# Routed rows turned later in a round, tiles of sorted rows loaded with four buffers and stored one tile later

**Profile.** How to read it: one execution, slowest core, us unless ns; L and a number is a source line. 1 busy time by engine, 2 the same in 40 slices (tenths; PEclk the granted TensorE clock), 3 DMA queues, 4 the chain that set the end, 5 groups by cost and what they waited for, 6 DMA issues and landing times.

```text
span 1824.5 us, 42341 instructions
## 1 busy us (share of the span) xinstructions
PE 1574.2 (86%) x14338; PEld 1329.1 (73%) x14338; DVE 1185.4 (65%) x3178; ACT 711.1 (39%) x1487; POOL 541.4 (30%) x614
## 2 busy tenths in 40 slices
PE   3899999977898899998799999999999999866686
PEld 2566666645777689997688888888888888766665
DVE  5888888775557655556466666666666666545565
ACT  2566666642232225554333333333333333333322
POOL 3555666513113310000222222222222221311155
PEclk9999999999899899999899999999999999878798
DMA  7566666622001014433200111111111010034334
GB/s 190 126 127 126 127 126 125 129 59 67 24 24 36 34 36 141 147 125 117 76 27 22 34 32 32 32 32 32 32 32 32 30 32 23 18 115 123 115 109 145
DMA packets 149019, 137.41 MB, mean 75 GB/s; under 512 B 12987, under 2 KB 138612, under 8 KB 148509
## 3 DMA queue, kind: packets, MB, share of 16 engines
q1 hardware_dynamic: 138076, 106.38, 23.3%
q0 software_dynamic: 10816, 29.54, 5.1%
HBM read 64.69 MB, written 71.19 MB: 74 GB/s over the span
## 4 chain that ended last, share of the span: by engine, by line
PE 58%; DVE 18%; issue 8%; ACT 5%; DMA 4%; another core or an unknown queue 2%; SPq 1%; POOL 1%; DVEq 1%; ACTq 0%; POOLq 0%
PE bank L631 11%; PE bank L632 10%; PE bank L633 10%; PE bank L1142 5%; PE bank L1170 3%; PE bank L693 3%; DMA xg<-sorted_x 3%; PE bank L702 2%; PE bank L716 2%; PE bank L657 2%; PE bank L733 2%; DVE x L2444 1%; POOL yg_f L1885 1%; PE bank L720 1%
## 5 line engine op out<-in xcount | busy, mean ns | idle before, releaser
L1845 POOL TENSOR_TENSOR probs_b<-probs_b,rs_b 128x512 f32<-128x512 f32 x64 | 66.8, 1044 | 448.0 <-DVE rs_b L2692 447.6
L1618 ACT ACTIVATE probs_b<-probs_b 128x512 f32<-128x512 f32 x64 | 40.5, 632 | 375.4 <-DVE probs_b L2682 375.4
L631 PE MATMUL bank<-xT_b_hi,m_hi 128*128 128x256 f32 x512 | 153.0, 299 | 19.0 <-ACT qT L1578 12.1
L631 PE MATMUL bank<-n_hi,oT_b_hi 128*128 128x256 f32 x512 | 155.3, 303 | 1.8 <-DVE x L2518 1.8
L632 PE MATMUL bank<-n_hi,oT_b_lo 128*128 128x256 f32 x512 | 150.6, 294 | 0.0
L633 PE MATMUL bank<-n_lo,oT_b_hi 128*128 128x256 f32 x512 | 150.2, 293 | 0.0
L632 PE MATMUL bank<-xT_b_hi,m_lo 128*128 128x256 f32 x512 | 144.9, 283 | 0.0
L633 PE MATMUL bank<-xT_b_lo,m_hi 128*128 128x256 f32 x512 | 144.8, 283 | 0.0
L1826 POOL DMA_INDIRECT xn_b<-sorted_y,place_of x62 | 60.4, 975 | 235.1 <-DMA sorted_y<-ys 180.9
L1142 PEld LDWEIGHTS bank<-ctxT_b,qT 128*128 128x128 f32 x1024 | 124.9, 192 | 2.7
L1388 ACT ACTIVATE probs_a<-probs_a 128x512 f32<-128x512 f32 x128 | 80.6, 630 | 113.2 <-DVE probs_a L2010 112.8
(11 more groups left out here) (395 smaller groups left out, 4725.2 us busy)
## 6 DMA issues: line engine op xcount, KB each, us to landing
sorted_x<-zeros SPq DMA_DIRECT2D x16, 2112.0 KB, 14.1
xg<-sorted_x SPq DMA_DIRECT2D x71, 128.0 KB, 2.1
sorted_y<-ys SPq DMA_DIRECT2D x71, 128.0 KB, 1.9
xg<-sorted_x SPq DMA_DIRECT2D x31, 256.0 KB, 2.7
sorted_y<-ys SPq DMA_DIRECT2D x31, 256.0 KB, 2.1
w_raw<-in_w SPq DMA_DIRECT2D x16, 408.0 KB, 3.9
x<-in_x SPq DMA_DIRECT2D x4, 1024.0 KB, 8.2
cx_raw<-in_ctx SPq DMA_DIRECT2D x32, 128.0 KB, 2.7
```

Source lines behind the costliest of these rows:

```text
L631: pe.matmul(dst, lh, rh, start=start, stop=False, skip_group_check=True)
L1845: pool.tensor_tensor(probs_b[b], probs_b[b], rs_b[:, b, :].unsqueeze(2).broadcast_to([P, G1, S]), ALU.mult).then_inc(s["b_probs"], 1)
```

**Old kernel.**

| | us |
|---|---|
| median of 3 runs | 1806.91 (1802.8 to 1808.75) |
| the profiled execution | 1826.4, span 1824.5 |
| first to last transpose of routed rows | 966.5 to 1472.6 |
| first to last transpose of sorted tiles | 1601.2 to 1730.0 |
| store of the last sorted tile landed | 1740.5 |

**Computes.**

```python
x = x + jnp.tanh(g_xattn[1]) * _L1_xattn_ref(_layernorm(x, axis=-1), ctx_1024, mask_BxS2_bf1, L1_xattn_Wq, L1_xattn_Wk, L1_xattn_Wv, L1_xattn_Wo)
x = x + jnp.tanh(g_ffn[1]) * _L1_ffn_ref(_layernorm(x, axis=-1), L1_ffn_Wg1, L1_ffn_Wg2, L1_ffn_Wup, L1_ffn_bup, L1_ffn_Wdown, L1_ffn_bdown)
...
# _L1_ffn_ref: 8 experts of 128 hidden units, the two best of each token
logits = jnp.tanh(xt @ Wg1.T) @ Wg2.T
_, top_idx = jax.lax.top_k(logits, K)
top_logits = jnp.take_along_axis(logits, top_idx, axis=1)
top_scores = jax.nn.softmax(top_logits.astype(jnp.float32), axis=1).astype(logits.dtype)
rows = jnp.arange(T)[:, None]
scores = jnp.zeros_like(logits).at[rows, top_idx].set(top_scores)
up = jnp.einsum('td,ehd->teh', xt, Wup) + bup
h = jax.nn.silu(up)
down = jnp.einsum('teh,eoh->teo', h, Wdown) + bdown
out = jnp.einsum('te,teo->to', scores, down)
```

**Patch.**

- NX1 goes from 3 to 4: four input buffers for tiles of sorted rows; the layout of the region moves with it. Before the loop all four loads are queued, and the load of the down biases (bd1) no longer waits for the last residual. In the loop the store of tile j-3 instead of j-2 follows the load.
- GpSimd's stage also copies the tile's two bias vectors (bupst, bdst, four buffers each); ScalarE and VectorE read these and no longer load the expert's number into a register.
- norm_f of the rows moves from the end of the round before to behind norm1 in the round that uses them; turn_f moves from behind scores1(i, 0) to behind project1(1, 0); the copy xh_f moves behind expo(1).
- In the first layer, one subtraction of GpSimd (dn_lo) is split into four by expert.

```diff
--- before.py
+++ after.py
@@ -63,7 +63,7 @@
 BLOCKS1 = (NT - FIRST_DENSE) // FT
 R1 = 2 * P
 NJ1 = TOP * FIRST_DENSE * P // R1 + E - 1
-NX1, NH1, NY1, NG1 = 3, 3, 3, 3
+NX1, NH1, NY1, NG1, NB1 = 4, 3, 3, 3, 4
 W1P = 8
 MAGIC = 1.5 * 2.0 ** 23
 
@@ -281,15 +281,17 @@
 
         r = Region(wide)
         xg1 = [r.take(f"xg1_{n}", 2, D) for n in range(NX1)]
+        bd1 = r.take("bd1", E, D)
+        bdst = [r.take(f"bdst{n}", D) for n in range(NB1)]
+        up1 = [r.take(f"up1_{n}", 2, KT, P, dtype=FR) for n in range(2)]
         xgh1, xgl1 = zip(*(r.halves(f"xg1_T{n}", KT, R1) for n in range(2)))
+        assert r.at <= wide + 2 * H1 * D
         hs1 = [r.take(f"hs1_{n}", R1) for n in range(2)]
         hgh1, hgl1 = zip(*(r.halves(f"hg1_T{n}", R1) for n in range(NH1)))
         ys1 = [r.take(f"ys1_{n}", 2, D) for n in range(NY1)]
-        up1 = [r.take(f"up1_{n}", 2, KT, P, dtype=FR) for n in range(2)]
-        assert r.at <= wide + 2 * H1 * D
-        bd1 = r.take("bd1", E, D)
         yg_f = [r.take(f"yg_f{n}", TOP, D) for n in range(NG1)]
         assert r.at <= wide + 4 * H1 * D
+        bupst = w1.take("bupst", NB1)
 
 
         f0 = {}
@@ -582,16 +584,15 @@
             sp.wait_ge(s["b_q_ready"], START + NA * 8)
             for n in range(2):
                 sp.wait_ge(s[f"rows_moved{n}"], 16 * TOP * (FT * NF + FIRST_DENSE) // 2)
-            for j in range(NX1 - 1):
+            for j in range(NX1):
                 load_rows1(j)
-            sp.wait_ge(s["b_resid"], START + NA * 2)
             sp.dma_start(bd1.rearrange("p e n -> p (e n)"), a["bdown"][0:E, :].rearrange("e n -> (e n)").unsqueeze(0).broadcast_to([P, E * D])).then_inc(s["w1_loaded"], 16)
             sp.wait_ge(s["c_added"], NT)
-            for j in range(NJ1 + 2):
+            for j in range(1, NJ1 + 3):
                 if j + NX1 - 1 < NJ1:
                     load_rows1(j + NX1 - 1)
-                if j >= 2:
-                    store_rows1(j - 2)
+                if j >= 3:
+                    store_rows1(j - 3)
                 if j == 6:
                     sp.wait_ge(s["bd_cleared"], 1)
                     sp.dma_start(f1["bd_raw"][0:KC, :], a["bdown"]).then_inc(s["sel1_loaded"], 16)
@@ -1024,7 +1025,7 @@
 
             pe.wait_ge(s["g_table_ready"], 1)
             pe.wait_ge(s["g_act_ready"], NF * NS0)
-            pe.wait_ge(s["dn_lo"], 2)
+            pe.wait_ge(s["dn_lo"], E)
             expert_at(0)
             turn_x0(0)
             for j in range(NJ + 2):
@@ -1194,11 +1195,11 @@
                         step(i + 1, *args)
 
                 scores1(i, 0, route is not None or late or last)
-                if route is not None:
-                    turn_f(i, route)
                 rest(outputs1, 3)
                 rest(project1, 0, 1)
                 scores1(i, 1)
+                if route is not None:
+                    turn_f(i, route)
                 rest(project1, 1, 0)
                 scores1(i, 2)
                 ahead(turn_x1)
@@ -1628,12 +1629,12 @@
                 expo(0)
                 if not first:
                     oth(i - 1, 3)
-                if route is not None:
-                    xh_f(i)
                 if late:
                     act.wait_ge(s["g_counted"], NF + NR)
                     act.activation(dl1, dl1, ACT.Tanh, scale=0.5).then_inc(s["g_exp_ready"], 1)
                 expo(1)
+                if route is not None:
+                    xh_f(i)
                 act.wait_ge(s["b_cx_loaded"], i * 32 + 32)
                 act.wait_ge(s["b_o_psum"], START + i * 8)
                 act.activation(cx_hi, cx_raw, ACT.Copy).then_inc(s["b_cxh"], 1)
@@ -1672,14 +1673,15 @@
             def silu_x2(j):
 
                 n = NJ + j
-                e = act.value_load(exi1[0:1, j:j + 1], min_val=0, max_val=E - 1)
                 act.wait_ge(s["x_gu_psum"], n + 1)
+                act.wait_ge(s["w1_split"], W1P + j + 1)
+                e = slice(j % NB1, j % NB1 + 1)
                 if j >= 2:
                     act.wait_ge(s["x_hl_ready"], n - 1)
                 if j >= NH1:
                     act.wait_ge(s["x_y_psum"], n - NH1 + 1)
-                act.activation(hs1[j % 2], bank[2 + j % 2][:, 0:R1], ACT.Silu, bias=bup[:, ds(e, 1)]).then_inc(s["x_silu"], 1)
-                act.activation(hgh1[j % NH1], bank[2 + j % 2][:, 0:R1], ACT.Silu, bias=bup[:, ds(e, 1)]).then_inc(s["x_hh_ready"], 1)
+                act.activation(hs1[j % 2], bank[2 + j % 2][:, 0:R1], ACT.Silu, bias=bupst[:, e]).then_inc(s["x_silu"], 1)
+                act.activation(hgh1[j % NH1], bank[2 + j % 2][:, 0:R1], ACT.Silu, bias=bupst[:, e]).then_inc(s["x_hh_ready"], 1)
 
             act.wait_ge(s["g_table_ready"], 3)
             xh_x2(0)
@@ -1808,7 +1810,8 @@
                 if i in (4, 5):
                     h = i - 4
                     pool.wait_ge(s["dn_hi"], h + 1)
-                    pool.tensor_tensor(dn_lo[h], dn_raw[h], dn_hi[h], ALU.subtract).then_inc(s["dn_lo"], 1)
+                    for e in range(0, E, 2):
+                        pool.tensor_tensor(dn_lo[h][:, e:e + 2], dn_raw[h][:, e:e + 2], dn_hi[h][:, e:e + 2], ALU.subtract).then_inc(s["dn_lo"], 1)
 
             def gather(tile):
 
@@ -1863,8 +1866,14 @@
                 if j >= 2:
                     pool.wait_ge(s["x_gu_psum"], NJ + j - 1)
                 for n, w in enumerate((w1_hi, w1_lo)):
-                    m = pool.tensor_copy(up1[j % 2][:, n], ffn1_view(w)[0][:, :, ds(e * P, P)])
-                m.then_inc(s["w1_split"], 1)
+                    pool.tensor_copy(up1[j % 2][:, n], ffn1_view(w)[0][:, :, ds(e * P, P)])
+                if j == 0:
+                    pool.wait_ge(s["w1_loaded"], 16 * (H1 + 8) + 16)
+                if j >= NB1:
+                    pool.wait_ge(s["x_y_ready"], NJ + j - NB1 + 1)
+                    pool.wait_ge(s["x_hh_ready"], NJ + j - NB1 + 1)
+                pool.tensor_copy(bupst[:, j % NB1:j % NB1 + 1], bup[:, ds(e, 1)])
+                pool.tensor_copy(bdst[j % NB1], bd1[:, ds(e, 1), :].rearrange("p a n -> p (a n)")).then_inc(s["w1_split"], 1)
 
             for j in range(NJ1):
                 stage(j)
@@ -2560,8 +2569,7 @@
 
             def norm_f(r, parity, before):
 
-                if before is not None:
-                    ve.wait_ge(s[f"rows_moved{parity}"], 16 * TOP * FT * NF // 2 + 64 * before)
+                ve.wait_ge(s[f"rows_moved{parity}"], 16 * TOP * FT * NF // 2 + 64 * before)
                 normalise_b(g1["xn"][parity], r, 0)
                 ve.sem_inc(s["g_xn_ready"], 1)
 
@@ -2701,6 +2709,8 @@
                     resid1(i - 1, 0)
                 if not last:
                     norm1(i + 1)
+                if route is not None:
+                    norm_f(i - 2, route, i // 2 - 1)
                 centre(1)
                 weigh(0)
                 if route is not None:
@@ -2742,8 +2752,6 @@
                 if more:
                     add_tile(i * 2 + 5)
                     stats_b(i + 2)
-                    if not first:
-                        norm_f(i - 1, 0 if route is None else 1 - route, None if route is None else i // 2 - 1)
 
             xT_low1(0)
             mask_row(0)
@@ -2776,13 +2784,11 @@
 
             def y_x2(j):
 
-                e = ve.value_load(exi1[0:1, j:j + 1], min_val=0, max_val=E - 1)
                 ve.wait_ge(s["x_y_psum"], NJ + j + 1)
-                if j == 0:
-                    ve.wait_ge(s["w1_loaded"], 16 * (H1 + 8) + 16)
+                ve.wait_ge(s["w1_split"], W1P + j + 1)
                 ve.wait_ge(s[f"x_stored{j % NY1}"], 16 * (len(range(j % NY1, NJ, NY)) + j // NY1))
                 ve.tensor_tensor(ys1[j % NY1], bank[4 + j % 2][:, :].rearrange("p (t n) -> p t n", t=2),
-                                 bd1[:, ds(e, 1), :].broadcast_to([P, 2, D]), ALU.add).then_inc(s["x_y_ready"], 1)
+                                 bdst[j % NB1].unsqueeze(1).broadcast_to([P, 2, D]), ALU.add).then_inc(s["x_y_ready"], 1)
 
             def split_bias():
                 ve.wait_ge(s["sel1_loaded"], 48)
```

**Estimate beforehand.** Both affected stretches were taken as set by TensorE and what it waits for: VectorE's normalised rows in the rounds, loaded rows in the sorted tiles. 1806.9 - 33 - 40 = 1734 us; predicted 1735 us, range 1710 to 1762.

**Outcome.** The kernel now needs 3.0% less time.

| | before | after |
|---|---|---|
| median, us | 1807.82 (1802.8 to 1808.75) | 1753.09 (1747.8 to 1754.21) |
| ratio | | 0.9697, 95% interval 0.967 to 0.9724 |
| profiled execution, us | 1826.4 | 1754.08 |
| first scores of the rounds to first turn of sorted tiles | 883.2 to 1601.2 = 718.0 | 873.4 to 1589.0 = 715.6 |
| first turn of sorted tiles to issue of their last store | 1601.2 to 1738.4 = 137.2 | 1589.0 to 1672.8 = 83.8 |

The kernel is 54.7 us faster. In the two profiled executions almost all of it lies in the sorted tiles: 53.4 us there, 2.4 us in the rounds. The profiled execution of before was 19 us above the median of its kernel. The first scores start 10 us later in it than after the change, and its last stretch is 6.7 us longer; in the seven traces of the changed kernel and the experiments that stretch is 77.8 to 80.5 us.

What follows compares the result with a forecast made beforehand.

Steps and rivals of the forecast that it cites:

- The tile term: Sorted tiles: loads run ahead with a later store and fourth buffer, removing 40 of TensorE's 43.1 us wait for rows.
- The clock: Sorted tiles: the granted clock may rise from 0.82; no time was given for it.
- The round term: Twelve routed rounds: moving transposes to where input is ready saves 4.5 or 1 us by kind of round, 33 us.
- the wait that it expected at project1 in every second round: Routed rounds: VectorE starts over 3.3 us late at the loop's end, so project1 waits there every second round.
- The way to the other side: Tiles and rounds: GpSimd paces tiles at over 4.5 us and norm_f keeps TensorE waiting, 1813 us; slower given 0.02.
- The other half of the fear: Routed rounds: VectorE's norm_f ahead of centre(1) makes TensorE wait as long as before; part of the 1813 us case.
- The last stretch: The tail from 1738 us, gathers and dense blocks: only shifts.

**Why the direction was right, and the two terms wrong.**

**The main cause.** The kernel before takes 1807.8 us, the changed kernel 1753.1. Most of these 54.7 us, some 41, come from SyncE's queue, which no longer puts each load of sorted rows behind a store that waits for the sum of the tile only five before it. With three buffers and the early store put back alone, the ratio to the kernel before went from 0.9697 to 0.9927, 41 us of the gain; the tile stretch took 120.1 us in place of 83.8. The loop was: sum, store, register load of the row number, load, landing, transposes, next sum, 7.6 us for two tiles in that run and 8.6 in the kernel before. With seven tiles between sum and load instead of five, four tiles share such a trip, 2.2 us each at most (estimated, 8.6 / 4), which is under the 2.57 us that a tile takes, so it no longer sets the pace. TensorE's wait for rows to land was 43.1 us before, 34.9 us with the old queue put back, and 2.2 us with the change. The rest is the copied biases (8.8 us in the tile stretch when they alone were undone) and the rounds (2.3 us).

**The tile term was right in kind and too small: 40 us forecast, 53.4 us in the traces** (137.2 to 83.8 us). It counted TensorE's wait alone. Two things were left out of the sum, though the first was named. The clock: with the gaps gone the granted clock rose from 0.80 to 0.96, and the same matmuls were busy 71.2 us in place of 89.1 us, 17.9 us less, while idle time fell by 35.7 us. The two make 53.6 us. Behind a gap 256-column matmuls took 0.41 to 0.42 us, the level of 1.2 GHz, and 0.28 us later, the level of 2.4 GHz. The Trainium skill, "TensorE: Matmul & The Clock Gate", section "What's actually happening", says that the array is granted 1.2 GHz when idle and 2.4 GHz when it works; the trace agrees, with these two durations. The biases: that GpSimd copies them was taken as neutral. With the biases read through register loads again the tiles took 92.6 us, 8.8 us more, and VectorE stood 11.6 us ahead of its sums waiting for nothing but its own instruction stream. The old queue alone put back 36.3 of the 53.4 us. The other 17.1 us are the biases, the parts not tried by themselves and what the executions differ by (the profiled one was 19 us above its kernel's median before, and 7.8 us below it with the queue undone); no run parts them further.

**The round term failed: 33 us forecast, 2.4 us in the traces.** The step that failed is where the transposes stand. The prediction said that they move to where their input is ready. It took turn_f to be behind project1(1, 0); it is ahead of it, behind scores1(i, 1). When TensorE gets there VectorE is at norm1 with norm_f still to do, and TensorE waits 1.6 us; in the rounds that begin a pass of the loop VectorE has oT_b_lo, the residual, norm1 and norm_f all before it, and the wait is 4.6 to 4.7 us. Together that is 34.3 us in twelve rounds, where it was 27.9 us. The wait had moved, not gone, and the half-clock stretch behind it with it. With the round part undone alone, the rounds took 717.9 us in place of 715.6. With turn_f moved behind project1(1, 0), they took 689.1 us and the kernel 1724.0 us (ratio 0.9568): 718.0 - 689.1 = 28.9 us, near the 33 us that the prediction had reckoned for that place. So the reckoning of the gap and of the clock behind it was near, and was done for another program. Over the twelve rounds before and with turn_f so moved, TensorE's idle time falls by some 13 us and its busy time by some 15 us for the same matmuls. Even the wait that it expected at project1 in every second round is there, 14.4 us in five rounds.

**The sum of 1734 us was 19 us low**, since a term 31 us too large and one 13 us too small partly cancel. That the time fell inside the range of 1710 to 1762 us is in part luck, and a reader should not take it for two good terms.

**The way to the other side came true in one half.** It was feared, for a time of 1813 us, that GpSimd, with five steps a tile, would pace the tiles at over 4.5 us. It is busy 41.6 of 83.8 us there, and a tile takes 2.57 us. The other half of the fear, that norm_f at its new place makes TensorE wait as long as before, is what happened, and it cost the round term. The last stretch only shifts: 77.8 to 80.5 us in the traces of the changed kernel and of the six experiments, and 86.1 us in that of before, whose execution was 19 us above its kernel's median. The split of dn_lo, counted as nothing, the earlier load of bd1 and the new layout were not tried by themselves.

**What is nearly full in the tiles now** is TensorE and VectorE together, busy 62.3 and 60.3 of the 72.8 us here:

```profile
1600.00:1672.80 72.80, 62.28 (x466) 57.16 (x467) 60.25 (x136) 39.99 (x85) 36.21 (x105) 0.98 0.62 195
```

**What to carry to other kernels.**

In a queue that issues loads and stores in program order, count how many tiles lie between the sum that a store waits for and the load queued behind that store. Take away the tiles by which the consumer runs ahead (three here: TensorE transposes a tile ahead of the down product of the tile three before it), and divide the trip from sum to sum by what is left. With the biases copied, five tiles gave 3.8 us a tile, and six 2.8 to 2.9 us, whether by one more buffer or by a store one tile later; the division gives 2.5 us for six, so it is a lower bound. (The Trainium skill, "Perfetto Trace Analysis", section "DMA Optimizations", says that with loops it may make sense to give inputs to one issuing engine and outputs to another; no run here tried it.)

Before a wait is booked as removed, write down the last instruction of the producer at the new place, and read the order of both engines there from the diff line by line. A consumer moved later gains nothing if its producer moves later too: 34.3 us of waiting in place of 27.9 us, and 26.5 us were to be had by moving the transposes 24 matmuls further.

Where waits of TensorE go, book the clock as well: 17.9 us of the 53.4 us in the sorted tiles were matmuls that ran faster.

**What the runs showed of the hardware that was not expected.**

- A gap of 1.56 us in an otherwise full TensorE was followed by some 4 us at the lower granted clock, in the changed kernel (0.42 us a matmul at 1006.7, 0.28 us at 1010.0), and one of 2.35 us before the change by some 5.5 us. Taking most of such gaps out of the rounds, by moving the transposes behind project1(1, 0), raised the clock there from 0.95 to 0.98.
- With the old queue put back into the changed kernel, seven executions spread over 15.5 us (1778.6 to 1794.1), while those of the changed kernel and of the five others spread over 2.5 to 6.4 us each. The kernel before, with the same queue, spread over 9.3 us in ten executions on the same chip (1797.4 to 1806.8), so the old queue does not bring so wide a spread by itself. Why is open.
